# A two-pass attention layer: maxima by query half, and the second pass 14 steps behind the first

**Profile.** The page is one execution under the profiler, slowest core; times in us unless marked ns, Lnnn a source line. Parts: engine busy times, 40 slices in busy tenths (PEclk is TensorE's granted clock), DMA queues, the critical chain, the costliest instruction groups (busy, mean ns, idle before and its releaser), DMA issues.

```text
span 1805.5 us, 19701 instructions
## 1 busy us (share of the span) xinstructions
PE 1376.1 (76%) x7128; PEld 516.9 (29%) x7128; DVE 1419.8 (79%) x2264; ACT 921.7 (51%) x977; POOL 730.1 (40%) x433
## 2 busy tenths in 40 slices
PE   3476856766684674466889988898999999899866
PEld 2322442232232222311222223232333322332211
DVE  5799779979979996699898777777887777877711
ACT  3333533263354332200677565666666666567676
POOL 0499457748856750400421224613236423123210
PEclk9699969988996997655999899989999999999988
DMA  7244354214413421400021210411121312111111
GB/s 241 95 161 145 92 163 161 92 63 163 152 35 131 161 98 34 126 3 19 36 65 31 43 31 7 113 27 28 29 44 48 75 30 45 28 32 27 20 49 34
DMA packets 76253, 134.45 MB, mean 74 GB/s; under 512 B 10806, under 2 KB 44598, under 8 KB 76054
## 3 DMA queue, kind: packets, MB, share of 16 engines
q1 hardware_dynamic: 61564, 116.41, 20.3%
q0 software_dynamic: 14592, 16.79, 4.9%
HBM read 107.35 MB, written 32.11 MB: 77 GB/s over the span
## 4 chain that ended last, share of the span: by engine, by line
PE 38%; DVE 30%; issue 19%; ACT 10%; DMA 1%; POOL 1%; SPq 0%; DVEq 0%; POOLq 0%; ACTq 0%
DVE top L1379 11%; PE ps L1852 9%; PE ps L1830 6%; ACT big L900 6%; DVE h_ring L1047 5%; PE ps L1840 4%; PE ps L1901 3%; PE ps L1911 3%; PE ps L1592 3%; DVE hc_ring L1054 3%; PE ps L1729 2%; DVE places L1359 1%; DVE dt_ L1108 1%; ACT L900 1%; PE ps L1541 1%
## 5 line engine op out<-in xcount | busy, mean ns | idle before, releaser
L1379 DVE TENSOR_REDUCE top<-ps 128x1 f32<-128x512 f32 x1024 | 646.5, 683 | 187.0 <-PE ps L1830 183.7
L900 ACT ACTIVATE big<-ps 128x1024 f32<-128x1024 f32 x512 | 493.9, 1026 | 322.2 <-PE ps L1840 320.4
L498 POOL TENSOR_TENSOR h_ring<-dtx,b_ring 128x1024 f32<-128x1024 f32 x128 | 310.7, 2435 | 106.6 <-DVE hc_ring L1054 93.6
L1830 PE MATMUL ps<-k_op,q_op 48*128 48x512 bf16 x1024 | 279.9, 414 | 78.9 <-DVE top L1379 72.2
L1047 DVE TENSOR_TENSOR_SCAN h_ring<-ps,h_ring 128x1024 f32<-128x1024 f32 x128 | 291.4, 2279 | 6.0 <-ACT ps L701 5.9
L1852 PE MATMUL ps<-big,v_grp 128*32 128x512 f32 x2048 | 288.3, 636 | 4.7 <-ACT o_T L908 4.0
L701 ACT ACTIVATE ps<-dt_,a_neg 128x1024 f32<-128x1024 f32 x128 | 142.4, 1117 | 263.2 <-DVE h_ring L1047 251.4
L632 POOL DMA_INDIRECT acc_dram<-y_out,row x64 | 100.8, 1574 | 424.5 <-DVE y_out L1425 384.6
L1592 PE MATMUL ps<-hc_ring,ident 128*128 128x512 f32 x512 | 248.6, 609 | 0.0
L1840 PE MATMUL ps<-q_op,k_op 51*128 51x512 bf16 x1024 | 206.8, 403 | 54.0 <-ACT big L900 38.0
L1584 PE MATMUL ps<-bc,pick 96*128 96x512 bf16 x256 | 81.6, 402 | 166.7 <-DVE hc_ring L1054 134.6
(11 more groups left out here) (216 smaller groups left out, 1452.4 us busy)
## 6 DMA issues: line engine op xcount, KB each, us to landing
b_ring<-b_dram SPq DMA_DIRECT2D x128, 512.0 KB, 3.6
q_op<-ops_dram SPq DMA_DIRECT2D x32, 192.0 KB, 3.5
k_op<-ops_dram SPq DMA_DIRECT2D x32, 192.0 KB, 4.3
ops_dram<-qk_parts SPq DMA_DIRECT2D x7, 768.0 KB, 3.6
w<-in_w POOLq DMA_DIRECT2D x16, 256.0 KB, 3.6
ops_dram<-qk_parts SPq DMA_DIRECT2D x7, 512.0 KB, 4.5
x_all<-in_x SPq DMA_DIRECT2D x4, 512.0 KB, 6.4
xn_all<-slots_dram SPq DMA_DIRECT2D x4, 512.0 KB, 6.1
```

What stands on the lines that cost most here:

```text
L498: nc.gpsimd.tensor_tensor(h_sb[i], dtx[:, h], b_sb[i], ALU.mult).then_inc(S("bx_ready"), 1)
L900: A(big[r % 2][:, 2 * pair:2 * pair + 2].rearrange("p j c -> p (j c)"), banks(bank, 2), ACT.Exp, scale=HD ** -0.5).then_inc(S("exp_done"), 1)
L1379: V.tensor_reduce(top2[:, c, h * NBLK + k:h * NBLK + k + 1], b_, AX_X, ALU.max).then_inc(S("top_done"), 1)
L1830: M(bank("top_done", n + 1), q_op[r, o, k * P:(k + 1) * P], k_op[r, o, cols[c]], start=True, stop=True).then_inc(S("s_ps"), 1)
```

**Timings so far.**

| | us |
|---|---|
| median of 3 runs | 1808.43 (1806.33 to 1810.73) |
| the profiled execution's own time | 1807.34 |
| its span | 1805.5 |
| TensorE matmul busy | 1376.1 (76%) |
| VectorE busy | 1419.8 (79%) |
| ScalarE busy | 921.7 (51%) |
| GpSimd busy | 730.1 (40%) |
| mean granted TensorE clock | 0.901 of full speed |

**Computes.**

```python
q, k, v = (proj(Wq, bq), proj(Wk, bk), proj(Wv, bv))
q = q * cos + rotate_half(q) * sin
k = k * cos + rotate_half(k) * sin
attn = jnp.einsum('bhqd,bhkd->bhqk', q, k) * scale
attn = jax.nn.softmax(attn, axis=-1)
out = jnp.einsum('bhqk,bhkd->bhqd', attn, v)
out = out.transpose(0, 2, 1, 3).reshape(b, t, d)
return out @ Wo.T + bo
```

**Patch.** The steps of the first pass within a group are ordered anew: the first eight steps now give the maxima of query half 0 for all four heads, and the next eight those of half 1. The small maximum, the turn, the split and the move through DRAM are done for each half, 32 times and not 16; the split still handles 32 rows. `LAG` is 14 and was 22. `FEED`, the loops' ends and the pair banks follow from it.

```diff
--- before.py
+++ after.py
@@ -40,7 +40,7 @@
 UNITS = 2 * E
 GROUPS = B * H // HG
 STEPS = 16 * GROUPS
-LAG = 22
+LAG = 14
 END = STEPS + LAG
 ROWS = 6 * HD
 NOT_PICKED = 512.0
@@ -55,6 +55,17 @@
 TURN, UP, DOWN = 0, 3, 8
 WINDOW = 2 * UNIT_STEPS
 SLOTS = 12
+
+
+def top_at(s):
+
+    pair, k = s % 8 // 4, 4 * (s % 16 // 8) + s % 4
+    return pair, k
+
+
+def top_col(h, k):
+
+    return 32 * (h // HG) + 16 * (k // 4) + 4 * (h % HG) + k % 4
 
 
 def unit_at(s, shift=0):
@@ -298,7 +309,7 @@
         xn_dram = nc.dram_tensor("xn_dram", (B * T, D), F32, kind="Internal").ap()
         acc_dram = nc.dram_tensor("acc_dram", (B * T, D), F32, kind="Internal").ap()
         ops_dram = nc.dram_tensor("ops_dram", (2, 2, 6 * P, T), BF16, kind="Internal").ap()
-        top_dram = nc.dram_tensor("top_dram", (2, 3, HG * NBLK, P), BF16, kind="Internal").ap()
+        top_dram = nc.dram_tensor("top_dram", (2, 3, HG * NBLK // 2, P), BF16, kind="Internal").ap()
 
         sems = {}
 
@@ -429,16 +440,16 @@
                         sp.dma_start(op[64 * a:64 * a + ROWS, 2 * (G % 4):2 * (G % 4) + 2],
                                      rows[:, 2 * g:2 * g + 2]).then_inc(S(f"ops_loaded{G % 2}"), 16)
 
-            def move_tops(G):
-
-                g = G % 4
-                sp.wait_ge(S("top_parts_ready"), G + 1)
-                sp.dma_start(top_dram[G % 2].rearrange("j r q -> r j q"),
-                             top_parts[32 * g:32 * g + 32]).then_inc(S("top_stored"), 16)
-                sp.wait_ge(S("top_stored"), 16 * (G + 1))
+            def move_tops(H2):
+
+                g, c = H2 // 2 % 4, H2 % 2
+                row0 = 32 * g + 16 * c
+                sp.wait_ge(S("top_parts_ready"), H2 + 1)
+                sp.dma_start(top_dram[c].rearrange("j r q -> r j q"), top_parts[row0:row0 + 16]).then_inc(S("top_stored"), 16)
+                sp.wait_ge(S("top_stored"), 16 * (H2 + 1))
                 for a in range(2):
-                    rows = top_dram[G % 2].rearrange("j (p a k) q -> a j p (k q)", a=2, k=NBLK)[a]
-                    sp.dma_start(q_op[64 * a + ROWS:64 * a + ROWS + 3, 2 * g:2 * g + 2], rows).then_inc(S(f"top_loaded{G % 2}"), 16)
+                    rows = top_dram[c].rearrange("j (p a k) q -> a j p (k q)", a=2, k=NBLK // 2)[a]
+                    sp.dma_start(q_op[64 * a + ROWS:64 * a + ROWS + 3, 2 * g:2 * g + 2, cols[c]], rows).then_inc(S(f"top_loaded{c}"), 16)
 
             def load_acc(b):
 
@@ -464,7 +475,8 @@
             for G in range(GROUPS):
                 if G + 1 < GROUPS:
                     load_ops(G + 1)
-                move_tops(G)
+                move_tops(2 * G)
+                move_tops(2 * G + 1)
                 if G % 4 == 1 and G // 4 + 1 < B:
                     store_rows(G // 4 + 1, 0)
                     store_rows(G // 4 + 1, 1)
@@ -1370,35 +1382,37 @@
 
             def maxima(s, c):
 
-                G, k = s // 16, s % 8
+                pair, k = top_at(s)
                 for j in range(2):
                     n = 4 * s + 2 * c + j
-                    h = (G % 4) * HG + 2 * (s % 16 // 8) + j
+                    col = top_col(s // 16 % 4 * HG + 2 * pair + j, k)
                     b_ = bank()
                     dve.wait_ge(S("s_ps"), n + 1)
-                    V.tensor_reduce(top2[:, c, h * NBLK + k:h * NBLK + k + 1], b_, AX_X, ALU.max).then_inc(S("top_done"), 1)
-
-            def group_tops(G):
-
-                g = slice(32 * (G % 4), 32 * (G % 4) + 32)
-                dve.wait_ge(S("top_done"), 64 * (G + 1))
-                if G:
-                    dve.wait_ge(S("top_ps"), G)
+                    V.tensor_reduce(top2[:, c, col:col + 1], b_, AX_X, ALU.max).then_inc(S("top_done"), 1)
+
+            def half_tops(H2):
+
+                g = slice(16 * (H2 % 8), 16 * (H2 % 8) + 16)
+                dve.wait_ge(S("top_done"), 32 * (H2 + 1))
+                if H2:
+                    dve.wait_ge(S("top_ps"), H2)
                 V.tensor_tensor(top[:, g], top2[:, 0, g], top2[:, 1, g], ALU.max).then_inc(S("top_ready"), 1)
 
-            def split_tops(G):
-
-                g = slice(32 * (G % 4), 32 * (G % 4) + 32)
+            def split_tops(H2):
+
+                g = slice(32 * (H2 // 2 % 4), 32 * (H2 // 2 % 4) + 32)
                 b_ = bank()[g, 0:P]
-                dve.wait_ge(S("top_ps"), G + 1)
-                if G >= 4:
-                    dve.wait_ge(S("top_stored"), 16 * (G - 3))
+                dve.wait_ge(S("top_ps"), H2 + 1)
+                if H2 % 2:
+                    dve.wait_ge(S("top_stored"), 16 * H2)
+                elif H2 >= 8:
+                    dve.wait_ge(S("top_stored"), 16 * (H2 - 6))
                 V.tensor_scalar(top_parts[g, 0, :], b_, 1.0, None, ALU.mult).then_inc(S("top_step"), 1)
-                dve.wait_ge(S("top_step"), 2 * G + 1)
+                dve.wait_ge(S("top_step"), 2 * H2 + 1)
                 V.tensor_tensor(top_rest[g, :], b_, top_parts[g, 0, :], ALU.subtract).then_inc(S("top_used"), 1)
-                dve.wait_ge(S("top_used"), G + 1)
+                dve.wait_ge(S("top_used"), H2 + 1)
                 V.tensor_scalar(top_parts[g, 1, :], top_rest[g, :], 1.0, None, ALU.mult).then_inc(S("top_step"), 1)
-                dve.wait_ge(S("top_step"), 2 * G + 2)
+                dve.wait_ge(S("top_step"), 2 * H2 + 2)
                 V.tensor_tensor(top_parts[g, 2, :], top_rest[g, :], top_parts[g, 1, :], ALU.subtract).then_inc(S("top_parts_ready"), 1)
 
             def divide(h):
@@ -1452,10 +1466,10 @@
                 while s < END and fed[0] < FEED[s][slot]:
                     n = fed[0]
                     maxima(n // 2, n % 2)
-                    if n % 32 == 31:
-                        group_tops(n // 32)
-                    if (n % 32 == 3 and n > 32) or n == 2 * STEPS - 1:
-                        split_tops((n - 3) // 32 if n % 32 == 31 else n // 32 - 1)
+                    if n % 16 == 15:
+                        half_tops(n // 16)
+                    if (n % 16 == 3 and n > 16) or n == 2 * STEPS - 1:
+                        split_tops(n // 16 if n % 16 == 15 else n // 16 - 1)
                     fed[0] += 1
 
             for i in range(BITS_AHEAD):
@@ -1822,8 +1836,8 @@
 
             def max_scores(s, c):
 
-                G, k = s // 16, s % 8
-                o = 2 * (G % 4) + s % 16 // 8
+                pair, k = top_at(s)
+                o = 2 * (s // 16 % 4) + pair
                 for j in range(2):
                     n = 4 * s + 2 * c + j
                     r = slice(64 * j, 64 * j + ROWS)
@@ -1853,10 +1867,10 @@
                           stop=(k == NBLK - 1), skip_group_check=True)
                 m.then_inc(S("pv_done"), 1)
 
-            def turn_tops(G):
-
-                bk = bank("top_used", G + 1)
-                pe.wait_ge(S("top_ready"), G + 1)
+            def turn_tops(H2):
+
+                bk = bank("top_used", H2 + 1)
+                pe.wait_ge(S("top_ready"), H2 + 1)
                 nc.tensor.transpose(bk[:, 0:P], top[:], ident[:]).then_inc(S("top_ps"), 1)
 
             def turn_o(h):
@@ -1922,8 +1936,8 @@
                     if n % 32 == 0:
                         pe.wait_ge(S(f"ops_loaded{n // 32 % 2}"), 64 * (n // 64 + 1))
                     max_scores(n // 2, n % 2)
-                    if (n % 32 == 3 and n > 32) or n == 2 * STEPS - 1:
-                        turn_tops((n - 3) // 32 if n % 32 == 31 else n // 32 - 1)
+                    if (n % 16 == 3 and n > 16) or n == 2 * STEPS - 1:
+                        turn_tops(n // 16 if n % 16 == 15 else n // 16 - 1)
                     fed[0] += 1
 
             for i in range(BITS_AHEAD):
@@ -1936,8 +1950,8 @@
                 e = list_at(s)
                 feed(s, 0)
                 if 0 <= r < STEPS:
-                    if r % 16 == 0:
-                        pe.wait_ge(S(f"top_loaded{r // 16 % 2}"), 32 * (r // 32 + 1))
+                    if r % 8 == 0:
+                        pe.wait_ge(S(f"top_loaded{r // 8 % 2}"), 32 * (r // 16 + 1))
                     scores(r, 0)
                 feed(s, 1)
                 if 0 <= r < STEPS:
```

**Predicted.** VectorE limits the first pass alone, TensorE and VectorE often wait for each other where both run, ScalarE is busiest in the tail. 1808.4 - 18 - 3 + 5 + 13, about 1805, taken as 1802 us; range 1788 to 1814.

**Outcome.** Change in run time: +0.23%.

The changed kernel takes 1812.95 us (median, 1811.68 to 1814.77) beside 1808.81 us for the kernel before (1806.05 to 1811.85). The ratio is 1.0023, with a 95% interval of 1.0015 to 1.0031: slower by 4 us, where faster was forecast.

What follows compares the result with a forecast made beforehand.

Steps and rivals of the forecast that it cites:

- The sixteen additional sets: Sixteen more sets of turn and split, each holding VectorE about 1.2 us: 16 times 0.5 to 1.2, say 13 us added.
- What hides in VectorE's idle time: Half of the added sets' cost should hide in VectorE's slack; with both passes running it is busy 78.25 of 100 us.
- The turn on TensorE: TensorE's turn in each added set comes on top of VectorE's about 1.2 us; no separate size given.
- The forecast's own way to a slower kernel: Extra sets cost their full 1.7 us with the turn, 27 us, through only three banks: about 1815 us; slower had 0.23.
- The eight steps less behind the last maximum: Eight of the 22 second-pass steps behind the last maximum go, at an estimated 2.3 us each: about 18 us saved.
- the last gate: Last of four gates, 4.8 us, now falls behind the last exponential, beside the outputs' last turn: another 3 us saved.
- Both passes in the head's steps: Head's steps 14 to 21 carry both passes, the bit search still in six, at the low clock: perhaps 5 us added.
- That the maxima would be there in time: The maxima are loaded about four steps before they are read, so no new wait there.
- From 1805 to 1802: The sum of about 1805 us was taken as 1802, the estimate for the turns being called nearer its upper end.

**Why the prediction was wrong.**

The main cause of the outcome is the price of the sixteen additional sets of small maximum, turn, split and move of the maxima. With them left out the changed kernel took 1787.13 us and not 1812.95 us, 25.8 us less; with them, but the second pass 22 steps behind as before, it took 1826.27 us, 17 us more than the kernel before. The shorter distance between the passes gives back 22 us where there are 16 sets (1787.13 against 1809.13 us for the kernel before, timed beside it) and 13.3 us where there are 32 (1826.27 to 1812.95 us). Either way some 4 us are left, by which the changed kernel is slower.

- **The sixteen additional sets** were priced at 0.5 to 1.2 us each, 13 us in all, because half of VectorE's 1.2 us was to hide in VectorE's idle time. This step failed. Measured were 1.1 us each with the passes 22 steps apart and 1.6 us each with 14. What it had wrong is one price for all places. In the profiles, the changed kernel against the same with 16 sets, the eleven additional sets of steps 64 to 240 took 4.5 us, 0.4 us each and less than was forecast; but the first few took 10.4 us from step 16 to 64, the last ones 4.4 us from step 240 to the last reduction, and 4.9 us came behind it, most of them as ScalarE's wait of 3.74 us for a load queued behind the last move of maxima. From step 16 to 34 the mean granted clock was 0.85 of full speed in place of 0.93. With the passes 22 steps apart 14.4 us of the loss lie in the middle instead, 1.3 us a set; why is open.
- **What hides in VectorE's idle time** differs by stretch. A small maximum and four operations, put on VectorE alone in the sixteen places, raised its busy time by 16.4 us and cost 17.1 us, as if it had no slack. That the two figures agree is luck and no proof: from step 64 to 240 these operations added 10.6 us to VectorE and nothing to the time (671.4 us against 671.5, at a clock of 0.97 in place of 0.96, which may have given some of it back), and from step 16 to 34 they added 2.0 us to VectorE and 9.9 us to the time, at a granted clock of 0.77 in place of 0.93. So the slack that the forecast counted on can be there in the middle, and isn't where both passes first run together. How much hides at an equal clock, and that the lower clock carries the early loss, is read from one trace and not tested.
- **The turn on TensorE**, 0.328 us long, was left without a figure of its own. Sixteen turns alone, whose results nobody reads, cost 11.5 us, 0.72 us each on the mean, as waits of VectorE for scores.
- **The forecast's own way to a slower kernel**, 1.7 us for each set through the three banks and 1815 us, came near the total by luck in part. Its mean price is near the measured 1.6 us, but with the other terms (1808.4 - 18 - 3 + 5 + 27) it gives 1819 us, and a full price everywhere isn't what the stretches show. The stated range ended at 1814 us, below this way's own figure.
- **One collision** that the forecast didn't have costs the changed kernel about 6.5 us. The split's last operation met a GpSimd multiplication of 2.38 us and took 2.31 us in place of 0.28; TensorE idled for 2.75 us, and its granted clock was 0.78 and 0.70 of full speed (a mean over stretches at 2.4 and at 1.2 GHz) in the 10 us around the stall and the 10 us behind them, where the kernel before has 1.00 in both. With the projections that feed GpSimd two steps later the changed kernel took 1806.50 us, 6.5 us less, while the same shift made the kernel before 4.6 us slower. That it is there doesn't by itself set 1.6 us apart from 1.1, since the kernel with 16 sets at 14 steps has it too. There the clock was 0.83 and 1.00 in the same two stretches, and the kernel recovered from most of its delay (8.0 us behind the kernel before at step 34, 3.3 at step 64), while the changed kernel did not (14.1 and 14.0); why it doesn't with 32 sets wasn't tried. The Trainium skill, "SBUF — State Buffer", section "SBUF: two separate sides", says that a VectorE operation with two SBUF inputs and a GpSimd operation that reads SBUF exclude each other, and that the one that starts first holds the shared ports for its whole length. The trace agrees: the VectorE operation ended 0.14 us behind GpSimd's.
- **The eight steps less behind the last maximum** were priced at 18 us, and the last gate hidden beside the turn of the outputs at 3 us. This held in sum: from the last reduction to the end are 60.8 us, and were 80.6, which is 19.8 us less. The gate is hidden but for about 0.6 us. A wait that wasn't foreseen took a part: ScalarE reaches the second gate sooner than its data, which is queued behind the last move of maxima, and idles 3.74 us where it was 1.26.
- **Both passes in the head's steps** were priced at 5 us. This held: the maxima are 5.7 us late at step 22, and 5.1 us with only 16 sets.
- **That the maxima would be there in time** held as far as the split and the move go: no step of the second pass waits for them; the wait behind them is the gate's.
- **From 1805 to 1802** the forecast went because 13 us for the sets was called nearer the upper end of its range. It is the middle of 8 to 19 us (16 times 0.5 to 1.2), and the step led 3 us further from the measured time. That time lies within the range of 1788 to 1814 us, but near its upper end.

**What to carry to other kernels.**

Price added work by stretch and not by one mean. Where two engines hand tiles to each other through few buffers, an engine that is busy for 77 or 78 of 100 us can come out no later for more work in one stretch (10.6 us more on VectorE, the stretch as long as before) and several times the added work later in another (2.0 us more, 9.9 us longer), so a total that equals the added busy time proves no mechanism: set the lengths of the stretches of both kernels side by side. A finer grain of synchronisation pays only if what it shortens is worth more than the copies of the fixed work; here eight steps gave 22 us with 16 sets and 13.3 us with 32, and the sixteen sets took 25.8 or 17 us. After a change of schedule search the per-operation maxima for an operation that is suddenly several times its median: it shows a collision that a small shift can remove.

**What the runs showed of the hardware.**

- A VectorE operation of 0.28 us with two inputs in SBUF took 2.31 us while a GpSimd operation of 2.38 us with two inputs in SBUF ran. With the sets doubled and the passes 22 steps apart it took 2.45 us at another place, and there one with a single SBUF input and bf16 output 1.59 us in place of 0.22. Reductions from PSUM beside such GpSimd operations kept their 0.68 us.
- The granted clock can fall with such a stall: 2.75 us without a matmul from 873.6 us on were followed by pairs of score matmuls of 0.61 us in place of 0.39, and the stretch from 880 to 890 us was granted 0.70, a mean of its two levels. It is not the same each time: after the same collision the kernel with 16 sets was granted 1.00 in that stretch. The Trainium skill, "TensorE: Matmul & The Clock Gate", section "What's actually happening", calls the lower level the default from which activity releases the clock; the trace agrees as far as TensorE was busy for 9.43 of the 10 us from 880 to 890, and the clock was back at 0.98 from 890 to 900 us.
- Sixteen turns of 128x128 in fp32 that nobody reads, 0.328 us long each, delayed a loop of two engines by 11.5 us, 0.72 us each on the mean.
